# Expert rows of a graph-and-experts layer: separate rows read back at the end, or weighted rows added one scatter at a time into a DRAM table

## What was changed

The table of separate rows is gone. A table of token sums (one row per token, and a spare tile) is preset in DRAM with x, and a table of the router's weights, two floats per token, is stored beside it. In each turn GpSimd gathers for each tile one weight per row from that table (4 bytes per partition), VectorE multiplies Y by it, and GpSimd scatters Y with `compute_op=ALU.add` into the sums. The scatters with addition go one at a time: each waits until the one before has landed. The gather for the tokens, now of turn n + 4, is issued between the two scatters of turn n. At the end four DRAM to DRAM DMAs copy the sums to the output; the read back, the multiply-adds and the stores in groups are removed.

```diff
-    y_dram = nc.dram_tensor("expert_rows", (DUMP + SC * P, D), F32, kind="Internal").ap()
+    acc_dram = nc.dram_tensor("token_sums", (NPAD + P, D), F32, kind="Internal").ap()
+    w_dram = nc.dram_tensor("token_weights", (2 * NPAD, 1), F32, kind="Internal").ap()
...
+            sp.dma_start(acc_dram[0:NPAD, :].rearrange("(t p) d -> p t d", p=P), BR).then_inc(s_acc, 16)
+            sp.wait_ge(s_msum, 1)
+            sp.dma_start(w_dram.rearrange("(t p k) a -> p t (k a)", p=P, k=2),
+                         route[:, 0:2 * NT].rearrange("p (t k) -> p t k", k=2)).then_inc(s_w_st, 16)
             for i in range(4):
                 sp.wait_ge(s_sc[i], 16 * NB)
-            (load_y: groups of rows to SBUF; store_out: groups of BR to out)
+            for i in range(4):
+                sp.dma_start(out[i * (N // 4):(i + 1) * (N // 4) if i < 3 else N, :],
+                             acc_dram[i * (N // 4):(i + 1) * (N // 4) if i < 3 else N, :]).then_inc(s_out, 16)
+            sp.wait_ge(s_out, 64)
...
-            def scatter_y(n, b, i, count, first):
+            def weights_of(n, b, i, count, first):
                 if not first:
                     for h in range(2):
                         pool.wait_ge(s_sc[2 * i + h], b * 16)
-                pool.tensor_copy(si[:, 2 * i:2 * i + 2], sidx[:, ds(n * 2, 2)]).then_inc(s_gcopy, 1)
+                pool.tensor_copy(sw[:, i], swidx[:, ds(n, 1)].rearrange("p a s h -> p (a s) h")).then_inc(s_gcopy, 1)
                 pool.wait_ge(s_gcopy, count)
+                pool.sem_inc(s_hold, 1)
                 for h in range(2):
                     j = 2 * i + h
-                    pool.wait_ge(s_yr, n * 2 + h + 1)
-                    pool.sem_inc(s_hold, 1)
-                    pool.indirect_dma_start(out=y_dram[:, :],
-                                            out_offset=bass.IndirectOffsetOnAxis(ap=si[:, j:j + 1], axis=0),
-                                            in_=Y[j], in_offset=None).then_inc(s_sc[j], 16)
+                    pool.indirect_dma_start(out=wr[:, j:j + 1], out_offset=None, in_=w_dram[:, :],
+                                            in_offset=bass.IndirectOffsetOnAxis(ap=sw[:, i, 1, h:h + 1], axis=0)
+                                            ).then_inc(s_wg[j], 16)
+            def add_y(n, b, i, h):
+                j = 2 * i + h
+                pool.wait_ge(s_yr, n * 2 + h + 1)
+                if j:
+                    pool.wait_ge(s_sc[j - 1], b * 16 + 16)
+                elif not (isinstance(b, int) and b == 0):
+                    pool.wait_ge(s_sc[3], b * 16)
+                pool.sem_inc(s_hold, 1)
+                pool.indirect_dma_start(out=acc_dram[:, :],
+                                        out_offset=bass.IndirectOffsetOnAxis(ap=sw[:, i, 0, h:h + 1], axis=0),
+                                        in_=Y[j], in_offset=None, oob_is_err=True, compute_op=ALU.add).then_inc(s_sc[j], 16)
...
             def turn(b, first, gathers):
                 for i in range(U):
                     n = b * U + i
-                    if i < gathers:
-                        gather_x(n + 3, 1 - i, n * 2 + 4, False)
-                        scatter_y(n, b, i, n * 2 + 5, first)
-                    else:
-                        scatter_y(n, b, i, n + ST + 1, first)
+                    weights_of(n, b, i, n * 2 + 5 if gathers else n + ST + 1, first)
+                    add_y(n, b, i, 0)
+                    if gathers:
+                        gather_x(n + 4, i, n * 2 + 6, False)
+                    add_y(n, b, i, 1)
...
             def result(n, es, b, i, first):
                 (for both tiles: Y[j] = down * scale + bias, as before)
-                                             op0=ALU.mult, op1=ALU.add).then_inc(s_yr, 1)
+                                             op0=ALU.mult, op1=ALU.add).then_inc(s_y0, 1)
+                for h in range(2):
+                    j = 2 * i + h
+                    dve.wait_ge(s_y0, n * 2 + (h + 1))
+                    dve.wait_ge(s_wg[j], b * 16 + 16)
+                    dve.tensor_scalar(Y[j], Y[j], wr[:, j:j + 1], None, ALU.mult).then_inc(s_yr, 1)
...
-            def final(t, y, rows):
-                (two multiply-adds of a token tile into BR; 25 tiles in groups of four)
```

More of the change, by code:

```diff
@@ L59, in build_gnn_moe @@
     EDGE_ROWS = ((0, FULL // 16 * 16), (FULL // 16 * 16, FULL))
-    DUMP = 2 * NPAD
     EW = E * KD * H
@@ L215, in build_gnn_moe @@
         lt16 = A[:, 22 * 256 + 64:22 * 256 + 64 + 2 * NT].bitcast(F16).rearrange("p (v t) -> p v t", v=2)
-        wts = route[:, 0:2 * NT].rearrange("p (k t) -> p k t", k=2)
+        wts = route[:, 0:2 * NT].rearrange("p (t k) -> p k t", k=2)
         gidx = route[:, 2 * NT:2 * NT + SC].bitcast(I32)
-        sidx = route[:, 2 * NT + SC:2 * NT + 2 * SC].bitcast(I32)
-        exp_i = route[:, 2 * NT + 2 * SC + 2:2 * NT + 2 * SC + 2 + NB * RECORD].bitcast(I32)
-        g0 = 2 * NT + 2 * SC + 2 + NB * RECORD
+        swidx = route[:, 2 * NT + SC:2 * NT + 3 * SC].bitcast(I32).rearrange("p (n s h) -> p n s h", s=2, h=2)
+        exp_i = route[:, 2 * NT + 3 * SC + 2:2 * NT + 3 * SC + 2 + NB * RECORD].bitcast(I32)
+        g0 = 2 * NT + 3 * SC + 2 + NB * RECORD
         gi = route[:, g0:g0 + 4].bitcast(I32)
-        si = route[:, g0 + 4:g0 + 8].bitcast(I32)
+        sw = route[:, g0 + 4:g0 + 12].bitcast(I32).rearrange("p (i s h) -> p i s h", s=2, h=2)
+        wr = route[:, g0 + 12:g0 + 16]
         XT16 = [A[:, 512 * i:512 * (i + 1)].bitcast(F16).rearrange("p (v k t) -> p v k t", v=2, k=KD) for i in range(2)]
@@ L229, in build_gnn_moe @@
         Y = [RS[:, 4 + i, :] for i in range(4)]
-        FIN = [A[:, 2048 * i:2048 * (i + 1)].rearrange("p (t k d) -> p t k d", t=4, k=2) for i in range(3)]
         def ps(name, shape, dt=F32):
@@ L299, in build_gnn_moe @@
             sem(n) for n in ("gcopy", "xgT", "xt", "h1", "gelu", "hs", "y", "yr"))
-        s_yload = [sem(f"yload{i}") for i in range(3)]
-        s_fin0, s_fin, s_out = sem("fin0"), sem("fin"), sem("out")
+        s_wg = [sem(f"wg{i}") for i in range(4)]
+        s_w_st, s_acc, s_y0, s_out = sem("w_st"), sem("acc"), sem("y0"), sem("out")
         block = ctx.enter_context(nc.Block())
@@ L558, in _ @@
             slot_id = A[:, 21 * 256 + 64:21 * 256 + 64 + SC]
-            pool.iota(slot_id, pattern=[[P, SC]], base=DUMP, channel_multiplier=1,
+            pool.iota(slot_id, pattern=[[0, SC]], base=NPAD, channel_multiplier=1,
                       allow_small_or_imprecise_dtypes=True).then_inc(s_tri, 1)
@@ L607, in turn @@
                     n = b * U + i
-                    if i < gathers:
-                        gather_x(n + 3, 1 - i, n * 2 + 4, False)
-                        scatter_y(n, b, i, n * 2 + 5, first)
-                    else:
-                        scatter_y(n, b, i, n + ST + 1, first)
-            for n in range(3):
+                    weights_of(n, b, i, n * 2 + 5 if gathers else n + ST + 1, first)
[3 more added lines that the diff above has]
+                    add_y(n, b, i, 1)
+            for n in range(4):
                 gather_x(n, n % 2, n + 1, n < 2)
-            turn(0, True, U)
+            pool.wait_ge(s_w_st, 16)
+            pool.wait_ge(s_acc, 16)
+            turn(0, True, True)
             with pool.Fori(1, NB - 2) as b:
-                turn(b, False, U)
-            turn(NB - 2, False, U - 1)
-            turn(NB - 1, False, 0)
+                turn(b, False, True)
+            turn(NB - 2, False, False)
+            turn(NB - 1, False, False)
         @block.scalar
@@ L1637, in _, with by_tile @@
             link(dve.tensor_copy(vi, vh.bitcast(I32)))
[L1638 to L1642, removed]
+            def by_tile(v):
+                return v.rearrange("p (n h) -> p n h", h=2)
+            dve.scalar_tensor_tensor(out=swidx[:, :, 1, :], in0=by_tile(tok), scalar=2.0, in1=by_tile(vi), op0=ALU.mult, op1=ALU.add)
+            link(dve.tensor_tensor(tok, tok, slot_id, ALU.subtract))
+            link(dve.tensor_tensor(tok, tok, filled, ALU.mult))
+            dve.tensor_tensor(swidx[:, :, 0, :], by_tile(tok), by_tile(slot_id), ALU.add).then_inc(s_routed, 1)
             dve.wait_ge(s_b2, 16)
```

## What the kernel has to compute

```python
weights = top_p / top_p.sum(axis=-1, keepdims=True)          # two per token
...
h = gelu(einsum('end,edh->enh', xe, W1) + b1[:, None, :])    # D = 256, H = 1024, E = 8
y = einsum('enh,ehd->end', h, W2) + b2[:, None, :]
y_tok = jnp.transpose(y, (1, 0, 2))
sel = jnp.take_along_axis(y_tok, top_idx[:, :, None], axis=1)
out = (weights[:, :, None] * sel).sum(axis=1)
...
x = x + graph_part(...)
x = x + expert_part(layernorm(x))                            # x: (3125, 256) f32
```

## The kernel as it stood

| what | before |
|---|---|
| median of 3 runs | 904.99 us (902.73 to 905.78) |
| the profiled execution | 900.57 us, its span 898.8 us |
| TensorE busy, 620 to 760 us | 140.00 of 140.00 us, granted clock 1.00 |
| VectorE / GpSimd busy there | 61.17 / 57.10 us |
| all engines' DMA share there | 0.15 |
| TensorE busy, 865 to 899 us | 0.00 us; VectorE 22.27 us |
| no DMA traffic | 493 to 517 us (0 GB/s) |
| scatter, issue to landing | 2.4 us (56 of them) |
| token gather, issue to landing | 2.8 us |
| one scaling of Y (128x256 f32), VectorE | 0.41 to 0.44 us |
| last store, 53 rows of 1 KB | alone on the queues from 894.2 us on |

### Profiler output for the unedited kernel

The page is one execution under the profiler, slowest core; times in us unless marked ns, Lnnn a source line. Parts: engine busy times, 40 slices in busy tenths (PEclk is TensorE's granted clock), DMA queues, the critical chain, the costliest instruction groups (busy, mean ns, idle before and its releaser), DMA issues.

```text
span 898.8 us, 20545 instructions
## 1 busy us (share of the span) xinstructions
PE 730.1 (81%) x6808; PEld 596.7 (66%) x6809; DVE 589.1 (66%) x1742; ACT 358.7 (40%) x683; POOL 339.0 (38%) x376
## 2 busy tenths in 40 slices
PE   5999698999999788655767119999999999999910
PEld 1399575887777667532367117989999999998810
DVE  7692779999999899569856852444444444444347
ACT  0100355555545444347845004444444444445500
POOL 1000005777677777424000372433334343443110
PEclk9955799999999999968555558999999999999965
DMA  8240027676656877872162001111111111111057
GB/s 321 87 154 3 29 89 242 226 251 218 222 181 190 260 235 239 290 238 100 47 251 83 0 12 36 49 48 47 47 47 47 47 47 47 53 47 44 25 186 265
DMA packets 60831, 113.42 MB, mean 126 GB/s; under 512 B 6836, under 2 KB 39896, under 8 KB 60379
## 3 DMA queue, kind: packets, MB, share of 16 engines
q1 hardware_dynamic: 47542, 76.82, 25.2%
q0 software_dynamic: 13056, 35.67, 12.4%
q10 hardware_dynamic: 164, 0.05, 0.0%
HBM read 87.02 MB, written 25.50 MB: 125 GB/s over the span
## 4 chain that ended last, share of the span: by engine, by line
PE 49%; DVE 30%; issue 9%; DMA 4%; POOL 4%; ACT 2%; DVEq 1%; SPq 0%; ACTq 0%; POOLq 0%
PE ph L1059 17%; PE pa L1076 8%; PE ph L1076 8%; DVE R L1298 6%; DVE R L1297 5%; PE ph L847 5%; DVE A L1318 3%; DVE R L1307 2%; POOL R L571 2%; PE pa L825 2%; PE pb L1012 2%; PE px L825 2%; DMA A<-expert_rows 2%; PE px L1044 2%; PE pa L882 2%
## 5 line engine op out<-in xcount | busy, mean ns | idle before, releaser
L530 POOL DMA_INDIRECT WALL<-message_table,route x160 | 176.8, 1105 | 192.3 <-DMA message_table<-WALL 137.1
L1059 PE MATMUL ph<-A,WALL 128*128 128x256 f16 (+1 forms) x1536 | 189.3, 262 | 2.4 <-ACT A L784 1.3
L797 ACT ACTIVATE A<-ph,params,small 128x256 f32<-128x256 f32 (+1 forms) x256 | 121.8, 533 | 165.7 <-PE ph L1059 165.7
L1670 DVE TENSOR_SCALAR A<-A,small 128x1024 f16<-128x1024 f32 (+1 forms) x64 | 43.2, 686 | 183.3 <-ACT A L797 183.3
L934 PE MATMUL ph<-WALL 128*128 128x160 f16 x1600 | 149.4, 234 | 15.9 <-DVE A L1318 13.2
L1059 PEld LDWEIGHTS ph<-A,WALL 128*128 x1536 | 139.7, 98 | 20.8 <-issue 3.7
L934 PEld LDWEIGHTS ph<-WALL 128*128 128x128 f16 x1600 | 117.9, 98 | 46.2 <-issue 9.7
L601 POOL DMA_INDIRECT expert_rows<-R,route x56 | 55.3, 987 | 171.9 <-DVE R L1656 162.8
L670 ACT ACTIVATE WALL<-pa 128x500 f16<-128x500 f32 x128 | 74.7, 585 | 97.1 <-PE pa L906 97.0
L1298 DVE TENSOR_SCALAR R<-WALL 128x500 f16<-128x500 f16 x256 | 94.4, 369 | 0.0
L1076 PE MATMUL pa<-WALL,A 128*128 x672 | 91.8, 273 | 0.0
(11 more groups left out here) (316 smaller groups left out, 980.4 us busy)
## 6 DMA issues: line engine op xcount, KB each, us to landing
S<-in_L_ffn_W SPq DMA_DIRECT2D x32, 512.0 KB
WALL<-in_L_ffn_W SPq DMA_DIRECT2D x11, 1024.0 KB, 5.3
w_parts<-WALL SPq DMA_DIRECT2D x16, 512.0 KB, 6.0
WALL<-w_parts SPq DMA_DIRECT2D x2, 4096.0 KB, 14.6
WALL<-in_x SPq DMA_DIRECT2D x8, 768.0 KB, 7.4
A<-expert_rows SPq DMA_DIRECT2D x6, 1024.0 KB, 7.6
message_table<-WALL SPq DMA_DIRECT2D x5, 640.0 KB, 3.3
token_table<-R SPq DMA_DIRECT2D x25, 128.0 KB, 1.7
```

Source lines behind the costliest of these rows:

```text
L530: pool.indirect_dma_start(out=GS[:, r, :], out_offset=None, in_=t_dram[:, :], in_offset=bass.IndirectOffsetOnAxis(ap=src_g[:, u * ROWS_G + ...
L797: last = act.activation(HF[:, c * SLOT_ROWS + h * w:c * SLOT_ROWS + (h + 1) * w], UP[:, c % 4, h * w:(h + 1) * w], ACT.Gelu, bias=params[: ...
L1059: last = pe.matmul(UP[:, c % 4, h * rows:(h + 1) * rows], w[:, ds(e, 1), k, c * P:(c + 1) * P].rearrange("p a h -> p (a h)"), XT16[i][:, v ...
```

## Measured

New time over old: 1.0371, so slower.

The changed kernel takes 938.19 us (median of 4 runs, 935.51 to 940.8) against 904.94 us: 1.0371 times the time before, 95% interval 1.0335 to 1.0407. It is slower by 33 us. The profiled execution has a span of 933.7 us against 898.8 us.

The account below looks back on a forecast made before the run. The prediction took TensorE to bound the loop still, at 10.92 us a turn. Its sum was 905 - 23 (tail replaced by copy) + 10 (later last landing) = 892 us, leaned to 895 for small loop slips, range 884 to 921 us.

Parts of the forecast that it names:

- it just fits: Expert loop: GpSimd's issues, weight landing, multiply and hand-over make 10.5 us a turn, within TensorE's 10.92 us.
- A dearer issue of the addition: Expert loop, side case: scatters with addition cost GpSimd more to issue, a cycle of 12 us, about 925 us in all.
- one scatter at a time does not bound the loop: Expert loop: a chained scatter's landing of up to 4.4 us hides behind the gathers.
- presetting the sums costs nothing: Before the loop: the preset is free because the queues move nothing from 493 to 517 us.
- The end: After the last landing: a 3.2 MB copy of 11 us replaces a tail of 34.5 us, so 23 us are gained.
- my way to 911 us: Final copy, strongest way to a slower kernel: pieces of 781 and 782 rows spread over few DMA engines, about 911 us.
- The 29 us that I gave for two engines to a piece: Final copy: near 29 us if two engines carry one piece, citing a 53-row store at 23 GB/s.
- The last two turns: Last two turns: four chained scatters and later weight gathers put the last landing 7 to 13 us later than before.

## Looking back

### Why the prediction was wrong

The forecast was 895 us with a range of 884 to 921 us and a chance of 0.65 for faster. Measured were 938.19 us, 3.7% slower than before.

**The main cause: GpSimd's round through a turn became longer than TensorE's work of a turn.** GpSimd carries out its DMA issues in program order, and a turn had four indirect DMAs before; it has six now, two of them dearer, and the last of its waits is for the answer to a gather it has only just issued. That round (the circle) takes 12.36 us in the turn of the table below and 12.74 us on average, TensorE needs 10.92 us, and from the first scatter to the first of the last two turns that is 331.46 us against 291.10 us: +40.4 us. TensorE stood still meanwhile for token gathers that GpSimd issued too late. Taking out the weight gathers and the multiplication alone gave a turn of 10.93 us and a kernel of 890.6 us; making the scatters plain alone gave 11.17 us and 895.8 us (the kernel before took 902.6 us beside them). Both had to be there for the loss: with either of them taken out, TensorE ran from 620 to 760 us without a gap.

**The step that failed: the sum for that circle, 10.5 us against TensorE's 10.92 us, "it just fits".** The circle was the right one, its terms were too small. In the order of the turn, forecast and measured in one turn:

| term | forecast | measured |
|---|---|---|
| first scatter and copy, to the token gather | 1.3 + 1.05 | 3.39 |
| two token gathers, to the second scatter | 2.25 | 2.70 |
| second scatter and copy, to the weight gather | 1.3 + 1.05 | 2.74 |
| weight gather until the multiplication starts | 2.8 | 2.26 |
| multiplication, hand-over to the next scatter | 0.8 | 1.27 |
| sum | 10.55 | 12.36 |

The two terms with a scatter are the worst, 1.4 us of the 1.8 us: I priced a scatter with addition by the rows of a plain one. With plain scatters the distance from a scatter to the gather behind it was 2.02 us, with addition 3.39 and 2.74 us in this turn. The hand-over was priced too low as well: before, a scatter started 0.9 us after VectorE had finished the first Y of a turn, and I had put 0.8 us for that and the multiplication of 0.35 us together. But the landing of the weights was priced too high, and the last two terms together are on forecast, 3.53 us against 3.6, by luck. Averaged over the 21 whole turns between 570 and 840 us, the parts are 3.09, 2.98 and 3.01 us and 3.65 us for the last two together, 12.73 us in all: there the token gathers too are 0.7 us over forecast, as much as each part with a scatter. Of that, 0.3 us is the gap in front of an indirect DMA (before, 1.30 us from one to the next and 0.98 us from one to a copy), which I had put on the scatters instead; why they take longer beyond that no run shows. With 0.4 us of slack forecast, no term could stand to be wrong. "A dearer issue of the addition" with a circle of 12 us and 925 us did stand in the prediction, as a side case; it was the case, and it was worth 938 us.

**What each part of the circle is worth.** With the weights asked for a turn ahead, and every instruction else in its place, a turn took 11.82 us on average instead of 12.74 us, and the kernel 911.5 us. So the round trip to the weights was about half of the excess of 1.83 us a turn over the kernel before, and the other half GpSimd's own work, without any wait for another engine. The granted clock stayed at 1.00 in that kernel, against 0.94 to 0.98 in the changed one; what part of the half that is was not separated.

**Where I was right: one scatter at a time does not bound the loop.** A landing of 3.8 us hides behind the gathers. With the waits between the scatters gone (each scatter into rows of its own) the mean turn stayed at 12.83 us and the kernel at 933.2 us. That presetting the sums costs nothing held too: from the first store of the token table to the first scatter it took 111.60 us, against 111.76 us before.

**The end, near the forecast.** The copy of 3.2 MB took 12.4 us from its first issue to the end of the kernel, against 11 us forecast, in place of 34.5 us: 22.1 us gained. That its pieces of 781 and 782 rows would go over few DMA engines, my way to 911 us, did not happen: the four copies took 76.1% of all 16 engines' time in these 12.4 us, 9.4 us, and 9 us was the forecast from the rate of a store over all queues. (The 29 us that I gave for two engines to a piece doesn't follow from the row I named: at 23 GB/s an engine, four such pieces side by side would take 17 us, and one after the other 70 us.) The Trainium skill (page "DMA: Bandwidth & Descriptors", section "Why a DMA increments its semaphore by 16 and not by 1") says that the number of engines is the largest up to 16 that divides the slowest dimension, and that software can split a contiguous one-dimensional range so that it spreads. By the first, an estimate from that page, 781 rows would go over 11 engines and 782 rows over 2; the 16 large packets of each copy agree with a split of the whole piece into 16 instead.

**The last two turns, a little dearer than forecast.** From the first of their four scatters to the last landing it took 20.97 us against 7.04 us, +13.9 us where I had 7 to 13 us. With scatters that don't wait for each other it was 15.6 us, with plain ones 15.7 us, and without the weight gathers and the multiplication 17.6 us.

**The sum as it came out:** first scatter 2.7 us later, loop +40.4, last two turns +13.9, end -22.1, together +34.9 us between the profiled executions. Of my terms the loop was wrong by some 37 us, every other by less than 4 us.

### What to carry to other kernels

Before work is moved to the queue of an engine that "idles", add up a whole round of that engine in program order, with waits for answers to its own requests counted in full; slack of 4% in such a sum is no slack. A DMA with a new option (here an addition) has a price of its own on the engine that issues it, and the plain form's row does not give it: treat it as an unknown in the forecast. A gather whose result is needed in the same turn should be issued a turn ahead, where it costs its issue but not its round trip.

### What the runs showed of the hardware that I had not expected

- A scatter with addition of 128 rows of 1 KB kept GpSimd busy for 1.62 us (median), the plain one for 1.00 us. The small copy that GpSimd runs next took 0.2 us behind a plain scatter (medians 0.19 and 0.20 us) and mostly 0.76 us behind one with addition, up to 2.2 us. Why the copy is slower was not tried. The landing took 3.8 us against 2.4 us.
- The DMA engines' busy share doubled with the addition: 0.30 at 47 GB/s between 620 and 760 us in the kernel with additions and without the weight gathers; 0.15, also at 47 GB/s, in the one with plain scatters.
- The Trainium skill ("DMA: Bandwidth & Descriptors", section "Rules for kernel authors") says that an accumulating DMA reads its destination and writes it later, so that the semaphore of the earlier one has to be waited for. The doubled share fits the additional read. What happens to the sums without that wait no run here shows; what the wait costs they do: 5 us in the last two turns (20.97 us against 15.62 us) and nothing in the loop.
- A gather of 4 bytes per row took GpSimd the same 1.0 us to issue as one of 1 KB per row, both of 128 rows, and landed after 2.3 us against 2.8 us. So the size of a row didn't set the price of the issue; the number of rows was not varied.
